# Sorting edges on 128 partitions in place of 125, with the first 96 columns placed and scattered ahead of the rest

**Profiler page.** How to read it: one execution, slowest core, us unless ns; L and a number is a source line. 1 busy time by engine, 2 the same in 40 slices (tenths; PEclk the granted TensorE clock), 3 DMA queues, 4 the chain that set the end, 5 groups by cost and what they waited for, 6 DMA issues and landing times. The chain is left out here.

```text
span 10786.0 us, 114972 instructions
## 1 busy us (share of the span) xinstructions
PE 6335.8 (59%) x20679; PEld 3983.0 (37%) x20679; DVE 6135.7 (57%) x20621; ACT 1212.2 (11%) x3342; POOL 6423.3 (60%) x6535
## 2 busy tenths in 40 slices
PE   0577156666555655555666646777773555575555
PEld 0344122223333333333333325666662333343333
DVE  6677267775555545545666666666666444444444
ACT  0000000000000000002333323333330000010000
POOL 3777766665666666665555534444435666626665
PEclk9888567776666676666666666777676777766667
DMA  2233111112111211112111111111111111111112
GB/s 39 58 71 71 34 41 45 45 46 52 46 47 47 46 53 47 46 46 49 42 42 42 42 41 33 37 36 37 36 29 52 42 42 43 42 46 46 46 46 53
DMA packets 392309, 486.57 MB, mean 45 GB/s; under 512 B 134290, under 2 KB 297944, under 8 KB 391350
## 3 DMA queue, kind: packets, MB, share of 16 engines
q0 software_dynamic: 206816, 377.82, 15.0%
q1 hardware_dynamic: 181770, 99.98, 3.3%
q10 hardware_dynamic: 3020, 1.36, 0.1%
HBM read 443.16 MB, written 37.85 MB: 45 GB/s over the span
## 5 line engine op out<-in xcount | busy, mean ns | idle before, releaser
L1185 PE MATMUL PS<-OH,RING 128*128 128x256 f32 x9684 | 3956.7, 555 | 2722.6 <-DVE OH L605 985.4
L1185 PEld LDWEIGHTS PS<-OH,RING 128*128 128x128 f32 x9684 | 2298.4, 266 | 4359.6 <-DVE OH L602 1396.5
L1697 POOL DMA_INDIRECT RING<-TAB,IDX x2418 | 2313.3, 957 | 1256.2 <-issue 660.9
L614 DVE TENSOR_TENSOR RA<-RA,PS 128x256 f32 x2418 | 1006.1, 416 | 1439.8 <-issue 649.5
L614 DVE TENSOR_TENSOR RB<-RB,PS 128x256 f32 x2424 | 1015.7, 419 | 1048.4 <-issue 639.9
L1713 POOL DMA_INDIRECT RING<-TABQ,IDX x806 | 778.4, 966 | 575.5 <-PE PS L1271 287.9
L1676 POOL DMA_INDIRECT REC<-RC x800 | 950.9, 1189 | 262.4 <-issue 242.6
L1697 POOL DMA_INDIRECT RING<-TABM,IDX x808 | 767.5, 950 | 543.1 <-issue 206.9
L1697 POOL DMA_INDIRECT RING<-TABN,IDX x808 | 767.3, 950 | 533.6 <-PE PS L1185 277.9
L602 DVE TENSOR_SCALAR OH<-IOTA,KEY,WE 128x256 f32<-128x256 f32 x2418 | 1022.8, 423 | 105.0 <-ACT RA L1493 50.0
L1271 PE MATMUL PS<-OH,RING 128*128 128x256 f32 x1612 | 762.8, 616 | 404.7 <-ACT OH L1517 211.8
(11 more groups left out here) (371 smaller groups left out, 6511.8 us busy)
## 6 DMA issues: line engine op xcount, KB each, us to landing
RING<-in_edge_attr_dram SPq DMA_DIRECT2D x808, 64.0 KB
RING<-TAB,IDX POOLq DMA_INDIRECT x2418
RING<-TABN,IDX POOLq DMA_INDIRECT x808
RING<-TABM,IDX POOLq DMA_INDIRECT x808
RING<-TABQ,IDX POOLq DMA_INDIRECT x806
REC<-RC POOLq DMA_INDIRECT x800
TAB<-HN SPq DMA_DIRECT2D x18, 512.0 KB, 3.2
RING<-TABG,IDX POOLq DMA_INDIRECT x544
```

The costliest lines, as they stand in the source:

```text
L614: v.tensor_tensor(sl, sl, PS[k % 4][:, 0:WN], ALU.add).then_inc(s_ad, 1)
L1185: t_.matmul(PS[t % 4][:, 0:WN], GD[:, t % 16, :], OH[:, t % 4, :], start=True, stop=True).then_inc(s_mm, 1)
L1697: p.indirect_dma_start(GD[:, t % 16, :], None, table, bass.IndirectOffsetOnAxis(ap=idx[:, t:t + 1], axis=0)).then_inc(s_ring[t % 16], 16)
```

**Starting point.**

- median of 3 runs: 10794.32 us (10794.21 to 10799.91)
- profiled execution: 10787.78 us, span 10786.0 us
- PE busy: 6335.8 us (59%)
- DVE busy: 6135.7 us (57%)
- ACT busy: 1212.2 us (11%)
- POOL busy: 6423.3 us (60%)
- DMA: 486.57 MB, mean 45 GB/s
- scatters to `REC0`, POOL L1676: 800, 950.9 us busy, 1189 ns each
- gathers of layer 0's rows, POOL L1697: 2418, 2313.3 us busy, 957 ns each

**Reference program.**

```python
edge_index = jnp.stack([src, dst])                  # dst is sorted, src is not
h = relu(layernorm(x))
x = x + L0(src, edge_type_200, dst, h, ...)         # heads = src, tails = dst
h = relu(layernorm(x)); x = x + L1(h, edge_index, ...)                 # softmax over edges of a dst
h = relu(layernorm(x)); x = x + L2(h, edge_index, edge_attr_128, ...)  # mean over edges of a dst
h = relu(layernorm(x)); x = x + L3(h, edge_index, edge_type_2, ...)

def _wgc_layer(h, W, rel_w, heads, rels, tails):    # three times in L0
    msg = rel_w[rels][:, None] * h[tails]
    agg = jax.ops.segment_sum(msg, heads, num_segments=N_ENT) + h
    return jnp.tanh(agg @ W)
```

**Change tried.** The edge arrays lie on 128 partitions: 127 rows of 782 columns and a last row of 686, filled up with a key that belongs to no window. Each load and the store of `REC1` become two DMAs, of 127 rows and of one row. The records `v0` are packed ahead of the placing, which therefore waits for all four edge arrays. The first 96 columns are placed in 25 rounds of their own, then the others; 88 scatters are issued before GpSimd reads the flag, 42 more ahead of the seven row reads that stood behind the first 96 scatters. The flag is summed by a matmul in place of GpSimd's all-reduce, and the join moves into the branch. The diff, without the lines inside the branch:

```diff
...
+SCOL = 782
+TAILC = E - 127 * SCOL
+CUT = 96
+DUMP = 7 * 16384 - 1
+FAR = 255 << 8
...
-SC_FIRST = 96
+SC_BRANCH, SC_FIRST = 88, 130
...
-        def edges(ap):
-            return ap.rearrange("(p c) -> p c", c=EC)
+        def load_edges(e, to, ap, s):
+
+            e.dma_start(to[0:127, :], ap[0:127 * SCOL].rearrange("(p c) -> p c", c=SCOL)).then_inc(s, 16)
+            e.dma_start(to[127:128, 0:TAILC], ap[127 * SCOL:E].rearrange("(p c) -> p c", p=1)).then_inc(s, 16)
 
         def slot(k, dt=I32):
-            v = RA[0:EP, k * EC:(k + 1) * EC]
+            v = RA[:, k * EC:k * EC + SCOL]
             return v if dt is F32 else v.bitcast(dt)
 
         def slotb(k, dt=I32):
-            v = RC[0:EP, k * EC:(k + 1) * EC]
+            v = RC[:, k * EC:k * EC + SCOL]
             return v if dt is F32 else v.bitcast(dt)
...
         def rs(k):
+            return ringf[:, k * EC:k * EC + SCOL]
...
+        FIRST = RB[:, 0:NW * CUT]
...
-            def place(c, key, nb, padded, msk, scn, pos, posi, work, name, t_sem, t_val):
-
+            def place(c, key, nb, padded, msk, scn, pos, posi, work, name, t_sem, t_val, first=None):
+
+                ep, ec = key.shape
                 cnt, offs, tmp, tot = (work[:, 32 * k:32 * k + nb] for k in range(4))
                 cum = work[:, 128:128 + nb]
                 v.memset(work[:, :], 0.0).then_inc(c.sem, c.one())
                 for b in range(nb):
...
+                cut = CUT if first else 0
+                if first:
+                    for b in range(nb):
+                        m, q = msk[b % 2].bitcast(I32)[:, 0:cut], FIRST[:, b * cut:(b + 1) * cut]
+                        v.wait_ge(c.sem, c.n)
+                        v.tensor_scalar(m, key[:, 0:cut], float(b), None, ALU.is_equal).then_inc(c.sem, c.one())
+                        v.wait_ge(c.sem, c.n)
+                        v.tensor_tensor_scan(q, work2[0:ep, 0:cut], m, offs[0:ep, b:b + 1], ALU.mult, ALU.add).then_inc(c.sem, c.one())
+                        v.wait_ge(c.sem, c.n)
+                        v.copy_predicated(pos[:, 0:cut], m, q).then_inc(c.sem, c.one())
+                    v.wait_ge(c.sem, c.n)
+                    v.tensor_copy(posi[:, 0:cut], pos[:, 0:cut]).then_inc(c.sem, c.one(first))
                 for b in range(nb):
-                    m = msk[b % 2].bitcast(I32)
+                    m = msk[b % 2].bitcast(I32)[:, cut:ec]
+                    start = FIRST[:, (b + 1) * cut - 1:(b + 1) * cut] if first else offs[0:ep, b:b + 1]
                     v.wait_ge(c.sem, c.n)
-                    v.tensor_scalar(m, key, float(b), None, ALU.is_equal).then_inc(c.sem, c.one())
+                    v.tensor_scalar(m, key[:, cut:ec], float(b), None, ALU.is_equal).then_inc(c.sem, c.one())
                     v.wait_ge(c.sem, c.n)
-                    v.tensor_tensor_scan(scn, work2[0:EP, :], m, offs[0:EP, b:b + 1], ALU.mult,
-                                         ALU.add).then_inc(c.sem, c.one())
+                    v.tensor_tensor_scan(scn[:, cut:ec], work2[0:ep, cut:ec], m, start, ALU.mult, ALU.add).then_inc(c.sem, c.one())
                     v.wait_ge(c.sem, c.n)
-                    v.copy_predicated(pos, m, scn).then_inc(c.sem, c.one())
+                    v.copy_predicated(pos[:, cut:ec], m, scn[:, cut:ec]).then_inc(c.sem, c.one())
                 v.wait_ge(c.sem, c.n)
-                v.tensor_copy(posi, pos).then_inc(c.sem, c.one(name))
+                v.tensor_copy(posi[:, cut:ec], pos[:, cut:ec]).then_inc(c.sem, c.one(name))
                 return cum
 
 
             wk, wscan, pos0, wi = rs(0), rs(1), rs(2), slotb(3)
             msk = [slotb(1, F32), slotb(2, F32)]
-            v.wait_ge(s_const, 16)
+            v.memset(RA[96:128, 0:4 * EC].bitcast(I32).rearrange("p (k c) -> p k c", c=EC)[:, :, TAILC:SCOL],
+                     FAR).then_inc(prep.sem, prep.one())
+            v.memset(slotb(0)[96:128, TAILC - 1:SCOL], FAR).then_inc(prep.sem, prep.one("tails"))
             v.memset(work2, 1.0).then_inc(prep.sem, prep.one())
-            v.wait_ge(s_src, 16)
+            v.wait_ge(s_src, 32)
+            own_done(prep)
             v.tensor_scalar(wi, slot(0), 8, None, ALU.arith_shift_right).then_inc(prep.sem, prep.one())
             own_done(prep)
             v.tensor_copy(wk, wi).then_inc(prep.sem, prep.one())
-            v.memset(pos0, 0.0).then_inc(prep.sem, prep.one())
-            own_done(prep)
-            cum0 = place(prep, wk, NW, True, msk, wscan, pos0, posi0, ST[:, 0:160], "pos", s_prep_t, 0)
-
-
-            own_done(prep)
+
+
             v.tensor_scalar(v0, slot(0), 255, 21, ALU.bitwise_and, ALU.logical_shift_left).then_inc(prep.sem, prep.one())
-            v.wait_ge(s_dst, 16)
+            v.wait_ge(s_dst, 32)
+            own_done(prep)
             v.tensor_scalar(wi, slot(1), 8, None, ALU.logical_shift_left).then_inc(prep.sem, prep.one())
             own_done(prep)
             v.tensor_tensor(v0, v0, wi, ALU.bitwise_or).then_inc(prep.sem, prep.one())
-            v.wait_ge(s_types, 32)
+            v.wait_ge(s_types, 64)
             own_done(prep)
             v.tensor_tensor(v0, v0, slot(2), ALU.bitwise_or).then_inc(prep.sem, prep.one("v0"))
+            v.wait_ge(s_const, 18)
+            own_done(prep)
+            cum0 = place(prep, wk, NW, True, msk, wscan, pos0, posi0, ST[:, 0:160], "pos", s_prep_t, 0, first="pos_first")
...
-            v.wait_ge(s_next, 48)
+            v.wait_ge(s_next, 32)
             own_done(prep)
             v.tensor_tensor(wi, slotb(0), slot(1), ALU.is_lt).then_inc(prep.sem, prep.one())
-            v.memset(ST[:, 620:621], 0.0).then_inc(prep.sem, prep.one())
-            own_done(prep)
-            v.tensor_reduce(ST[0:EP, 620:621], wi, AX_X, ALU.max).then_inc(prep.sem, prep.one("flag_max"))
-            v.wait_ge(s_flag, 1)
-            v.tensor_copy(FLG, ST[:, 621:622]).then_inc(prep.sem, prep.one("flag"))
+            own_done(prep)
+            v.tensor_reduce(ST[:, 620:621], wi, AX_X, ALU.max).then_inc(prep.sem, prep.one("flag_max"))
+            v.wait_ge(s_prep_t, 3)
+            v.tensor_copy(FLG, PS[3][:, 0:1]).then_inc(prep.sem, prep.one("flag"))
...
-            v.sem_inc(s_join, 1)
-            v.wait_ge(s_join, 4)
+                v.sem_inc(s_join, 1)
+                v.wait_ge(s_join, 4)
...
+            totals(ST[:, 0:NW], s_prep_t)
+            t_.wait_ge(prep.sem, prep.at["flag_max"])
+            t_.matmul(PS[3][:, 0:1], ONES[:, :], ST[:, 620:621], start=True, stop=True).then_inc(s_prep_t, 1)
...
-            a_.dma_start(slotb(0)[0:124, :], dst[1:1 + 124 * EC].rearrange("(p c) -> p c", c=EC)).then_inc(s_next, 16)
-            a_.dma_start(slotb(0)[124:125, 0:EC - 1], dst[1 + 124 * EC:E].rearrange("(p c) -> p c", p=1)).then_inc(s_next, 16)
-            a_.dma_start(slotb(0)[124:125, EC - 1:EC], dst[E - 1:E].rearrange("(p c) -> p c", p=1)).then_inc(s_next, 16)
+            a_.wait_ge(prep.sem, prep.at["tails"])
+            a_.dma_start(slotb(0)[0:127, :], dst[1:1 + 127 * SCOL].rearrange("(p c) -> p c", c=SCOL)).then_inc(s_next, 16)
+            a_.dma_start(slotb(0)[127:128, 0:TAILC - 1], dst[1 + 127 * SCOL:E].rearrange("(p c) -> p c", p=1)).then_inc(s_next, 16)
...
+            p.iota(rs(4).bitcast(I32), pattern=[[-1, SCOL]], base=DUMP, channel_multiplier=0).then_inc(s_const, 1)
+            p.wait_ge(s_const, 17)
+            p.tensor_copy(rs(2), rs(4).bitcast(I32)).then_inc(s_const, 1)
+
+
+            def scatter(c):
+                if c >= 8:
+                    p.wait_ge(s_put[c % 8], 16 * (c // 8))
+                p.indirect_dma_start(REC0, bass.IndirectOffsetOnAxis(ap=posi0[:, c:c + 1], axis=0), v0[:, c:c + 1],
+                                     None).then_inc(s_put[c % 8], 16)
+
+            p.wait_ge(prep.sem, prep.at["pos_first"])
+            p.wait_ge(s_pad, 16 * (NTB + 1))
+            for c in range(SC_BRANCH):
+                scatter(c)
+
+
             p.wait_ge(prep.sem, prep.at["flag"])
...
-            p.sem_inc(s_join, 1)
-            p.wait_ge(s_join, 4)
-
-
-            def scatter(c):
-                if c >= 8:
-                    p.wait_ge(s_put[c % 8], 16 * (c // 8))
-                p.indirect_dma_start(REC0, bass.IndirectOffsetOnAxis(ap=posi0[:, c:c + 1], axis=0), v0[:, c:c + 1],
-                                     None).then_inc(s_put[c % 8], 16)
-
-            p.wait_ge(prep.sem, prep.at["v0"])
-            p.wait_ge(s_pad, 16 * (NTB + 1))
-            for c in range(SC_FIRST):
+                p.sem_inc(s_join, 1)
+                p.wait_ge(s_join, 4)
+
+            for c in range(SC_BRANCH, SC_FIRST):
+                if c == CUT:
+                    p.wait_ge(prep.sem, prep.at["pos"])
                 scatter(c)
             p.wait_ge(s_recx, 16)
             p.wait_ge(prep.sem, prep.at["tb"])
             for b in range(NTB):
                 p.indirect_dma_start(RRI[:, b, :], None, RECX,
```

(81 more changed lines are left out.)

**Forecast.** The prediction took GpSimd's scatters to bound the kernel where the change acts: a first scatter 15 us later, less 27 us for 18 fewer scatters, gave -12 us, so 10782 us, range 10745 to 10812.

**Outcome.** The kernel now needs 4.9% more time.

The kernel after the change takes 11323.86 us (median of 8 runs, 11301.29 to 11342.58); the kernel before, on the same chips, takes 10794.06 us (8 runs, 10785.03 to 10808.61). The ratio is 1.0488, 95% interval 1.0475 to 1.0502: 530 us more, where 10782 us had been predicted. The profiled execution took 11321.7 us, its span 11319.9 us.

The account below looks back on a forecast made before the run.

Parts of the forecast that it names:

- saved 18 of them: GpSimd's scatters in layer 0: their number falls from 800 to 782, 18 times 1.49 us, 27 us saved.
- shifted the first: Start of GpSimd's scatters: first scatter at 111 + 55 = 166 us, 15 us later than before.
- the pass over the edge attributes: Pass beside the scatters: starts some 60 us later and fits into the 216.5 us for which VectorE stood idle.
- The scatter's own cost: GpSimd's issue of scatters: 1.49 us for each, before and after the change.
- The loads on one engine: Edge loads before the placing: 127 rows use one DMA engine, so 2.05 MB take 111 us.
- The rate: Speed of the one DMA engine that carries the loads of 127 rows: 18.5 GB/s.
- The way to end slower that the prediction named: Edge loads: two queues share one engine at 15 GB/s, loads land at 137 us, kernel takes 10808 us.
- The placing: Rounds ahead of the first scatter: about 0.95 us each with 96 columns, 25 rounds 24 us instead of 90 us.
- Counting: Step between edge loads and placing: 25 times 1.03 us, with the small steps 29 us.

**Why the prediction was wrong.**

The prediction took the kernel to be bound by GpSimd's scatters, saved 18 of them and shifted the first, and came to 12 us less. It also said that the pass over the edge attributes would start 60 us later and fit into the 216.5 us for which VectorE stood idle before the scatters' result. That step failed: it let the pass keep its pace beside changed scatters. The pass started 101 us later (449 us instead of 348 us) and ran at a sixth of its pace while scatters went on. With scatters of 125 rows in the changed kernel it started 53 us later, at 401 us, and did fit, as the prediction had it.

**The main cause.** The change put the edges on 128 partitions, so each scatter carries 128 rows instead of 125. GpSimd issues such a scatter faster (shortest 0.97 us instead of 1.18 us), one in 1.34 us instead of one in 1.48 us between 500 and 750 us. Beside these scatters, SyncE's sequencer takes 0.70 us for a register instruction that else takes 0.03 us, and starts one per 1.4 us; a tile of the edge attribute pass, four such instructions, takes 5.6 us instead of 0.94 us. The pass, hidden behind the scatters before, ended at 1849 us instead of 1110 us, 740 us later; 208 of them were covered by the idle time, and 530 us were lost. Scatters of 128 rows alone, put into the kernel before, made it 11332.6 us (one run; the kernel before took 10797.1 us). Scatters of 125 rows in the changed kernel made it 10763.9 us, 0.24% below the kernel before. And 128 rows with a filling operation of GpSimd between the scatters, one scatter in 1.61 us, made it 10847.6 us (one run), with the pass at its full pace. So the number of rows for itself isn't enough: the scatters have to follow each other closely.

**What stays open.** Which part of the chip SyncE's instructions wait for isn't in the trace. TensorE slows down as well, but whether by instructions of its own that come late or by its waits for SyncE's loads isn't separated. VectorE's MOVEs keep their 36 ns, so not every engine is hit. No run scattered 125 rows at a shorter interval, so whether a short interval alone is enough, or has to come with small packets (32 B instead of 100 B, and as slow with 112 rows, 28 B, and 120 rows, 32 B), wasn't tried. Nor was the same interval reached without a pause between the scatters, so the rate and the pause aren't told apart. The times all come from executions whose span and clock were recorded with them, so whether the pace is as slow when nothing is recorded isn't shown. The slow pace outlasts the last scatter by 25 us. The scatters' own data aren't what is worked off in that time: their last packet is at 1241 us.

**The scatter's own cost.** The sum took 1.49 us for a scatter of either kind. With 128 rows it is 1.40 us on average ((1239.2 - 144.6) / 781), so the scatters ended 127 us earlier than before. That would have been a gain larger than all that the change was forecast to bring, and it bought nothing, as the pass had become the last to end.

**The loads on one engine.** That 127 rows go to one DMA engine was right. Cut into 112 and 15 rows, the first scatter came at 68.9 us instead of 144.6 us, and the kernel took 11245.4 us instead of 11323.9 us. The Trainium skill, "DMA: Bandwidth & Descriptors", section "Why a DMA increments its semaphore by 16 and not by 1", states that 127 partitions make one engine, and these runs agree. The rate was mis-sized: the prediction took 18.5 GB/s, and the store of 127 rows kept 6.3% of 16 engines busy, one engine, at 0.39 MB in 18 us, 22 GB/s. The loads were in at 89 us instead of 111 us, and the first scatter came at 144.6 us instead of 166 us. The way to end slower that the prediction named, this engine at 15 GB/s, wasn't the one that came.

**The placing.** Right: 0.95 us a round of 96 columns was forecast, and 0.21 + 0.42 + 0.27 = 0.90 us of work, 1.0 us a round, was measured. Counting took 24.2 us of work for 25 windows and 0.9 us of pauses, 1.00 us each where the forecast used 1.03.

**What the plan is worth without the trap.** With 125 rows in each scatter the changed kernel took 10763.9 us, ratio 0.9976 [0.9965, 0.9986]. That kernel scatters 2250 edges less, so its time is only near that of a whole one. The first scatter came 6 us earlier and there were 18 scatters fewer; their end was at 1344 us instead of 1366 us, which gives 22 of the 33 us won. The rest wasn't traced.

**Excluded causes.** With the join outside the branch again the changed kernel took 11327.3 us, and with no flag, branch or join in it 11315.4 us; the join inside the branch in the kernel before gave 10800.5 us against 10792.3 us. A lower clock of TensorE isn't it either: the slow stretch shows a granted clock of 0.50, 1.2 GHz, in the changed kernel and of 1.00, 2.4 GHz, in the one whose loads were cut into 112 and 15 rows, with 88 matmuls in the same 250 us in both.

**What to carry to other kernels.**

When a change touches the shape of what a saturated queue issues, even by three rows of 128, ask what its new rate does to the engines that work beside it, and look at the length of their register instructions in the trace, for each engine: SyncE's 29 ns against 700 ns tells such a disturbance at once, and VectorE's 36 ns in both kernels doesn't. Work that is hidden behind a queue is hidden only as long as it keeps its own pace, so a slack of 216 us is no cover for a pass that can become six times slower. A faster issue isn't a gain in itself: here 1.61 us between scatters of 128 rows beat 1.34 us by 476 us (11323.9 - 10847.6).

**What the runs showed of the hardware that was not expected.**

- An indirect scatter of 4-byte records took GpSimd 1.18 us at least with 125 rows and 0.94 to 0.99 us with 112, 120 and 128 rows: three rows more were cheaper to issue.
- Beside back-to-back scatters of the shorter kind SyncE's MOVE took 700 ns instead of 29 ns, while VectorE's MOVE stayed at 36 ns. TensorE did 88 and VectorE 89 instructions in 250 us instead of 529 and 527, with the DMA engines at a share of 0.06. It ended about 25 us after the last scatter.
- A fill by GpSimd between two scatters, one scatter in 1.61 us instead of 1.34 us, took it away (one run).
